# Written turn tables in place of a rotation for four interleaved streams on one core

## The diff under test

`TURNS` holds one written string for each kind of loop. Every stream has as many turns as before (24, 16 or 29 in a round), in another order; `BEHIND` and all else stay.

```diff
-TURNS = ("3210" * 24, "3210" * 16, "3210" * 29, "3210" * 24)
+MIXING = ("312032102103210323103201023121303201032321020231130310213332012013210210301312203120321032103120")
+TURNS = (MIXING,
+    ("3210132023123002103213113020312032103021302320321010321131032021"),
+    ("321203103210321032103210323012103201321021032310321032102130321031203210210323102031203123103231"
+     "02103210321032103210"),
+    MIXING)
 BEHIND = ((0, 2, 6, 8), (0, 2, 8, 10), (0, 2, 8, 10), (0, 2, 6, 8))
```

## The computation

```python
def rwkv(x, state, w):                        # layers 0 and 3; 32 heads of 8
    xa = ln(x); sx = shifted(xa, state) - xa
    m = einsum('blfd,fde->blfe', tanh((xa + sx * maa_x) @ maa_w1), maa_w2)
    xk, xw, xv, xr, xg = xa + sx * (maa + m)  # five mixes
    decay = exp(-exp(td + tanh(xw @ td_w1) @ td_w2))
    r, k, v, g = xr @ Wr.T, xk @ Wk.T, xv @ Wv.T, silu(xg @ Wg.T)
    for t in range(128):                      # per head, state s of 8x8
        a = k[t][:, None] * v[t][None, :]
        out[t] = r[t] @ (u * a + s);  s = a + decay[t][:, None] * s
    x1 = x + (groupnorm(out) * g) @ Wo.T
    xc = ln(x1); sx2 = shifted(xc, state) - xc
    return x1 + sigmoid((xc + sx2 * fr) @ Wfr.T) * (relu((xc + sx2 * fk) @ Wfk.T)**2 @ Wfv.T)

def perceiver(ctx, x, mask):                  # 16 heads of 16, keys: ctx and x
    o = softmax(mask_out(q(x) @ k([ctx, x]).T / 16)) @ v([ctx, x])
    y = rmsnorm(o @ out_w + out_b + x)
    return gelu(y @ w1 + b1) @ w2 + b2 + x    # 256 -> 1024 -> 256

def decoder(x, ctx, ltor, cross):             # 16 heads of 16
    x = x + attention(ln1(x), ln1(x), ltor) @ w_ao + b_ao
    x = x + attention(ln2(x), ctx, cross) @ w_co + b_co
    return x + gelu(ln3(x) @ w1 + b1) @ w2 + b2

x = rwkv(x, ctx, L0); x = perceiver(ctx, x, mask); x = decoder(x, ctx, ...); return rwkv(x, ctx, L3)
```

## Baseline

| what | value |
|---|---|
| median of 3 runs | 2121.64 us |
| the profiled execution | 2120.39 us, its span 2118.6 us |
| mean granted TensorE clock | 0.876 |
| busy: TensorE matmul, VectorE, ScalarE, GpSimd | 1780.9, 1173.4, 845.4, 508.7 us |
| matmuls | 16416 |
| the chain that ended last, by engine | TensorE 62%, VectorE 21%, issue 11%, ScalarE 4% |

### One profiled run, no edit

How to read it: one execution, slowest core, us unless ns; L and a number is a source line. 1 busy time by engine, 2 the same in 40 slices (tenths; PEclk the granted TensorE clock), 3 DMA queues, 4 the chain that set the end, 5 groups by cost and what they waited for, 6 DMA issues and landing times.

```text
span 2118.6 us, 44806 instructions
## 1 busy us (share of the span) xinstructions
PE 1780.9 (84%) x16416; PEld 1553.0 (73%) x16416; DVE 1173.4 (55%) x2470; ACT 845.4 (40%) x2057; POOL 508.7 (24%) x484
## 2 busy tenths in 40 slices
PE   5889797987789888988789879889887898797987
PEld 4677685876678777877779778778776686685866
DVE  2756648476344333343674754746755647567384
ACT  2232242433234444445446445445442243332423
POOL 1314233231000000001342432423423223142231
PEclk9788796887999999999999989899898687787978
DMA  3000000000110000000200000000000000000000
GB/s 146 1 18 5 7 17 3 20 1 22 57 67 11 23 13 25 13 21 14 75 1 17 20 11 27 1 14 17 1 9 6 6 16 1 18 6 6 17 1 11
DMA packets 33328, 40.73 MB, mean 19 GB/s; under 512 B 7776, under 2 KB 32480, under 8 KB 32608
## 3 DMA queue, kind: packets, MB, share of 16 engines
q1 hardware_dynamic: 33120, 37.76, 5.5%
HBM read 29.36 MB, written 8.39 MB: 18 GB/s over the span
## 4 chain that ended last, share of the span: by engine, by line
PE 62%; DVE 21%; issue 11%; ACT 4%; DMA 1%; DVEq 1%; SPq 0%; ACTq 0%
PE ps L697 58%; DVE arena L1355 5%; DVE arena L1344 3%; ACT arena L1057 2%; PE ps L1018 2%; DVE mx L1509 1%; DVE arena L1520 1%; DVE arena L1459 1%; DVE arena L1361 1%; DVE arena L1518 1%; PE ps L882 1%; DVE arena L1323 1%; ACT sq L1057 1%; DVE arena L1495 1%; ACT L1057 1%
## 5 line engine op out<-in xcount | busy, mean ns | idle before, releaser
L697 PE MATMUL ps<-arena,wa 128*128 128x128 f32 (+3 forms) x3968 | 567.2, 306 | 26.6 <-POOL arena L1643 13.4
L697 PEld LDWEIGHTS ps<-arena,wa 128*128 128x128 f32 (+3 forms) x3968 | 518.2, 211 | 66.0 <-issue 36.8
L697 PE MATMUL ps<-arena,wb 128*128 128x128 f32 (+4 forms) x3584 | 504.6, 302 | 24.5 <-POOL arena L1643 9.9
L697 PEld LDWEIGHTS ps<-arena,wb 128*128 128x128 f32 (+4 forms) x3584 | 458.5, 207 | 58.6 <-issue 37.7
L1057 ACT ACTIVATE arena<-ps 128x256 f32<-128x256 f32 (+5 forms) x480 | 261.6, 558 | 541.4 <-PE ps L697 418.4
L1618 POOL TENSOR_TENSOR rs<-sd,cst 128x1 f32<-128x1 f32 x128 | 83.6, 653 | 964.9 <-ACT sd L1057 964.7
L1355 DVE TENSOR_TENSOR_SCAN arena<-arena 128x128 f32<-128x128 f32 x512 | 252.6, 534 | 8.8
L697 PE MATMUL ps<-arena 128*32 128x128 f32 (+2 forms) x3584 | 149.7, 306 | 19.9 <-DVE arena L1459 8.8
L1628 POOL TENSOR_TENSOR arena<-arena 128x256 f32<-128x256 f32 x160 | 116.2, 747 | 176.1 <-DVE arena L1323 175.3
L697 PEld LDWEIGHTS ps<-arena 128*32 128x32 f32 (+1 forms) x3584 | 112.7, 147 | 47.0 <-issue 27.9
L697 PE MATMUL ps<-arena,cst 128*32 128x256 f32 (+1 forms) x640 | 80.2, 485 | 77.0 <-DVE arena L1361 72.8
(11 more groups left out here) (106 smaller groups left out, 2263.3 us busy)
## 6 DMA issues: line engine op xcount, KB each, us to landing
between<-X SPq DMA_DIRECT2D x48, 128.0 KB, 1.7
xin<-between SPq DMA_DIRECT2D x48, 128.0 KB, 2.2
wa<-in_dec SPq DMA_DIRECT2D x1, 4369.0 KB, 14.8
cin<-in_ctx SPq DMA_DIRECT2D x32, 128.0 KB, 3.0
wb<-in_perc SPq DMA_DIRECT2D x1, 3723.0 KB, 18.4
wa<-in_rwkv SPq DMA_DIRECT2D x1, 2672.0 KB, 9.1
wb<-in_rwkv SPq DMA_DIRECT2D x1, 2672.0 KB, 9.9
xin<-in_x SPq DMA_DIRECT2D x16, 128.0 KB, 2.0
```

The source lines that it names most:

```text
L697: return pe.matmul(o, lhsT, rhs, start=start, stop=stop, skip_group_check=True)
```

## Forecast, written ahead of the run

TensorE was taken to bound the kernel, 1780.9 of 2118.6 us being matmuls, so 338 us at most to win. Terms -12 - 15 - 8 - 5 + 8 = -32 us gave 2089 us, range 2045 to 2126.

## Timing with the edit

Run time went down by 4.7%.

The kernel with the written tables takes 2023.53 us (median of 4, 2017.24 to 2025.3) against 2120.72 us before (median of 4, one run more than stood ahead of the prediction): 97 us less by the medians. The ratio is 0.9525 with a 95% interval of 0.9504 to 0.9546, so 4.75% less by the ratio. The forecast was 2089 us with 2045 as the lower end of its range; the direction was right and the size was three times too small.

What follows compares the result with a forecast made beforehand.

Steps and rivals of the forecast that it cites:

- room: First and last stretch, mostly mixing loops: TensorE busy 407.90 of 500 and 431.89 of 518 us, so time to win.
- the four waits: TensorE's stands for state product, decoder's maximum shift, squares and GpSimd's product before the bonus matmul: 174.7 us together.
- TensorE's wait for the state product: Mixing loops, after the scans: gap before its matmul becomes 6, 2, 3, 3; a fifth less, -15 of 72.8 us.
- The wait for the decoder's subtraction of the maxima: Decoder, maximum shift: table only swapped locally, -8 of 43.7 us.
- The wait for the squares of the norms: Squares of the norms: -5 of 34.9 us.
- The wait for GpSimd's product before the bonus matmul: Mixing loops, bonus step: gap becomes 5, 3, 3, 6 for streams 0 to 3; about half, -12 of 23.3 us.
- New short waits: Places where the table has new short gaps (333, 11, 22): give back about 8 us.
- The gaps: Turns of other streams between two steps of one stream, three in the rotation; wait savings were estimated from these.
- The rival of the gaps: Mixing loops, experiments' theory: table moves scans from under GpSimd's product; cut gives rotation 2070 to 2095 us; no chance given.
- The other side: Mixing rounds: doubled turns add 51 us of short gaps, leaving 2156 us; slower by over 0.5% had chance 0.17.
- The banks: PSUM bank each tile gets moves with the order; conflicts can't be read from the trace, no size given.

## Afterwards

### Why the prediction was right in direction and wrong in size

The main cause: the written tables let TensorE stand less often and less long for other engines, and with these stands went stretches in which the matmuls run at half clock. In the profiled executions, 2118.6 us long before and 2023.5 us after, TensorE's idle time fell from 338 to 292 us and the busy time of the same 16416 matmuls from 1780.9 to 1731.3 us. The time at half clock, 2 x (1 - mean granted clock) x span, fell from 525 to 413 us, in 67 and then 55 stretches; TensorE was busy in 429 and 359 us of it, from which the clock's part of the 49.6 us of busy time is an estimated 31 to 35 us. The other 15 to 18 us are not explained by the clock.

- **A term was missing.** The prediction took TensorE's idle time, 338 us, as the most that any order can win, held the busy time fixed, and summed waits alone: -12 - 15 - 8 - 5 + 8 = -32 us. The traces show the busy time 49.6 us lower, over half of the 95.1 us by which the span fell. The idle time alone, -45.5 us, would have come to about 2076 us, inside the forecast's range of 2045 to 2126; the missing term took the time out of it, to 2023.53. The granted clock (0.82 and 0.81 in the first and last stretch) was read as "room" and not as a price. That the clock is a cause and not a companion was shown by the order before, the rotation, with four useless matmuls put in front of the state product's matmul in every mixing round of every stream: more work, half-clock time from 525 to 388 us, and 2082.63 us against 2125.35 us.
- **Three of the four waits were the right ones, their sizes not.** TensorE's wait for the state product, a VectorE product behind its scans, was to fall by 15 us and fell by 35.2 (72.8 to 37.6). The wait for the decoder's subtraction of the maxima was to fall by 8 and fell by 15.6. The wait for the squares of the norms was to fall by 5, for which no reason was given, and fell by 25.0 (34.9 to 9.9); it lies in the perceiver (15.2 to 1.9 us) and the decoder (13.1 to 4.1), whose tables the prediction didn't count through. The wait for GpSimd's product before the bonus matmul was to fall by 12, because two of four streams got 5 and 6 turns in place of 3 before that step, and rose by 0.9. New short waits gave back some 29 us, not 8. That the idle time came out near the sum (-45.5 against -32 us) is luck: no term was within a factor of 1.9 of what it measured, and the misses offset each other.
- **Which loops.** The prediction put 27 of its 40 us of saving into the mixing loops and nothing into the perceiver beyond the squares. With the new table in the mixing loops alone the kernel gained 46.6 us, in the decoder alone 22 us; the remaining 28 us (35 by the ratios) are left for the perceiver's table and the hand-overs, not run by themselves.
- **The gaps.** That more turns between a step and its input shorten the stands held, stream by stream. Before the state product's matmul the turns went from 3 for each stream to 6, 2, 3 and 3 for streams 0 to 3, and the waits from 22.2, 3.6, 37.0 and 10.1 us to 0, 10.1, 27.4 and 0: gone where the gap was widened, longer where it was narrowed. That streams 2 and 3 each lost some 10 us with the same gap is not explained by it. Before the bonus matmul stream 3 got 6 turns in place of 3, and its 17.5 us fell to 1.2 at most; stream 0 got 5, but had nothing to lose; stream 1 kept 3, and its wait rose from 5.7 to 23.0 us. With seven of the eight rows of a long GpSimd product left out and the mixing table alone, that wait was 9.9 us, so more than half of it came from another product in the same engine's list: turns in between are not time in between.
- **The rival of the gaps.** A rival for the state product was that scans on VectorE stop standing behind that long product of 2.36 us (16 scans held for nearly all of it before, one after). Without the seven rows the mixing table still won 34.2 us where it had won 46.6, so the rival's part is some 12 us of the time, not clear of the noise, and half of the fall in this wait.
- **The other side.** The prediction's way to a slower kernel, doubled turns that cost more than widened ones save, is not what happened here. How much an unlucky order can cost was shown: one set of tables with as many pairs of turns out of order, but at random places, took 2453.82 us, 15.6% more than the rotation, with 857 us at half clock. Irregularity alone is no gain. Whether the places or the doubled turns made it slow stays open: the mixing table at random has 11 doubled turns, the written one 4.
- **The banks.** The prediction said that conflicts over PSUM banks couldn't be read from the trace, and gave them no term. They are a condition of the gain: the new order with the banks dealt in the rotation's order took 2208.15 us, and the rotation with the banks of the new order 2303.28 us, both slower than before, with TensorE waiting for tiles still in use. In the change the deal follows the order by itself.

What stays open is why the last loop gained 5 us between its marks where the first, with the same table, gained 30, and how the 28 us divide between the perceiver and the hand-overs.

### What to carry to other kernels

Where TensorE serves several interleaved streams and its clock falls behind stands, price a stand twice: its own length and what the matmuls behind it lose at half clock; here 45.5 us of idle time came with an estimated 31 to 35 us from the clock. The two do not move in a fixed ratio: the decoder's table alone took 37 us from the time at half clock with 2 us less idle time, so the idle total is a poor measure of an order. Change the order of turns and the deal of the PSUM banks together, and put the extra turns in front of the steps that the list of waits names, since as much disorder elsewhere cost 15.6% in the one case that was run. A useless matmul in a tile that is about to be overwritten is a cheap way to test what the clock is worth.

### What the hardware showed that was not expected

- Across nine kernels with the same 16416 matmuls, spans from 2023.5 to 2448.2 us, the time at full clock stayed between 1591 and 1628 us. Nearly all of the difference between a good and a bad order was time at half clock. The constant rest hides two moves that offset each other: with the random tables TensorE was busy at full clock for 142 us less than in the rotation and idle at full clock for 139 us more.
- A scan of 128x128 takes 424 ns in the median and up to 2383 ns when GpSimd's product (2.36 us) has started just before it: the 16 long ones started 0.27 us after such a product and ended 0.28 us after its end. The source view of the scans in the kernel before (min/median/max ns):

```profile
L1355 DVE TENSOR_TENSOR_SCAN arena<-arena x512: 391/424/2383, 58.5 to 2081.7; 128x128 f32<-128x128 f32 x171
```

The Trainium skill, "SBUF — State Buffer", section "Who interferes with whom", says that a VectorE instruction with two SBUF inputs contends with a GpSimd instruction that reads SBUF. These scans read both inputs from SBUF, and the trace agrees: 2.69 us for two where 0.74 us is usual.
- Transposes follow the clock as other matmuls do: eight took 1.06 us at full and 1.94 us at half clock.
